# Attention over 3136 tokens in nine chunks of queries instead of seven

**Profiler page.** One profiled execution on the slowest core, in us unless ns is written; L12 is line 12 of the kernel. 1 busy time (PEld: TensorE's weight loads), 2 busy tenths in 40 slices (PEclk: granted clock), 3 DMA queues, 4 the chain that ended last, 5 costly groups with the idle time before them and its releaser, 6 DMA issues. The chain is left out here.

```text
span 950.2 us, 19446 instructions; the slowest of 8 cores (946.6 to 950.2 us)
## 1 busy us (share of the span) xinstructions
PE 868.5 (91%) x7944; PEld 328.7 (35%) x7944; DVE 697.4 (73%) x995; ACT 629.7 (66%) x1218; POOL 147.8 (16%) x136
## 2 busy tenths in 40 slices
PE   4999999798898998998999999999988998899998
PEld 3543444343433332222222222223234443333333
DVE  2678777567799998997998998960048847977776
ACT  2655565875346667887888888889966187554553
POOL 0499200008100000000000000000020001244443
PEclk9999999999799999999999999999999999999999
DMA  8000000005300000000000000000000000045443
GB/s 208 5 2 1 2 1 1 0 1 121 84 1 2 1 2 1 1 2 1 2 2 1 1 2 1 1 2 1 2 1 1 1 1 0 1 105 143 85 107 72
DMA packets 19160, 23.09 MB, mean 24 GB/s; under 512 B 9920, under 2 KB 16992, under 8 KB 18912
## 3 DMA queue, kind: packets, MB, share of 16 engines
q1 hardware_dynamic: 18272, 19.60, 8.9%
q0 software_dynamic: 512, 1.61, 0.7%
q10 hardware_dynamic: 288, 0.66, 0.3%
HBM read 16.06 MB, written 0.97 MB: 18 GB/s over the span
## 5 line engine op out<-in xcount | busy, mean ns | idle before, releaser
L1064 ACT ACTIVATE PR<-ps 128x512 f32<-128x512 f32 (+2 forms) x700 | 333.4, 636 | 95.6 <-PE ps L1026 92.7
L746 DVE TENSOR_REDUCE pmx<-ps 128x2 f32<-128x896 f32 x343 | 356.6, 1087 | 45.9 <-PE ps L734 43.2
L1026 PE MATMUL ps<-QB,KB 98*32 98x512 f16 (+2 forms) x2800 | 203.5, 362 | 13.8 <-ACT QB L779 7.2
L996 PE MATMUL ps<-PR,V 128*32 128x512 f32 (+2 forms) x1400 | 166.8, 551 | 1.1 <-ACT PR L1064 1.1
L457 DVE TENSOR_TENSOR PR<-PR 128x784 f32<-128x784 f32 x100 | 97.9, 1032 | 33.7 <-ACT PR L537 33.7
L1026 PEld LDWEIGHTS ps<-QB,KB 98*32 98x32 f16 x2800 | 62.4, 95 | 158.0 <-ACT PR L1064 101.3
L537 ACT ACTIVATE PR<-ps 128x784 f32<-128x784 f32 x100 | 75.9, 826 | 53.8 <-PE ps L412 53.3
L734 PE MATMUL ps<-G,hall 64*128 64x448 f16 x560 | 92.4, 360 | 11.9 <-DVE pmx L746 11.7
L1299 ACT ACTIVATE PR<-ps 128x448 f32<-128x448 f32 x112 | 60.7, 544 | 57.3 <-PE ps L1247 55.0
L1337 DVE TENSOR_TENSOR PR<-PR,ps 128x448 f32<-128x448 f32 x112 | 66.9, 621 | 27.3 <-ACT PR L1299 27.3
L1617 POOL TENSOR_SCALAR X<-X,par 128x392 f32<-128x392 f32 x4 | 5.1, 1285 | 454.1 <-POOLq L969 454.1
(11 more groups left out here) (226 smaller groups left out, 845.5 us busy)
## 6 DMA issues: line engine op xcount, KB each, us to landing
KB<-gate_rows SPq DMA_DIRECT2D x96, 112.0 KB, 3.1
KB<-in_w_e SPq DMA_DIRECT2D x2, 512.0 KB, 8.4
QB<-Z SPq DMA_DIRECT2D x8, 112.0 KB, 3.3
KB<-G SPq DMA_DIRECT2D x8, 112.0 KB, 3.8
xt<-in_x SPq DMA_DIRECT2D x2, 392.0 KB, 7.2
out<-V SPq DMA_DIRECT2D x7, 112.0 KB, 2.6
QB<-Z SPq DMA_DIRECT2D x8, 84.0 KB, 3.4
KB<-G SPq DMA_DIRECT2D x8, 84.0 KB, 3.4
```

Source lines behind the costliest of these rows:

```text
L746: dve.tensor_reduce(pmx[:, 2 * n:2 * n + 2, kc:kc + 1], ps[:, 3 + 2 * (g % 2):5 + 2 * (g % 2), 0:QC], AX.X, ALU.max).then_inc(max_read[g % ...
L996: mm = pe.matmul(ps[32 * h:32 * h + 32, 7, 0:w], V[:, k, 32 * h:32 * h + 32], PR[:, k % PV_SLOTS, h, 0:w], start=(k == 0), stop=(k == KT - 1))
L1026: mm = pe.matmul(ps[KEY_TILE * q:KEY_TILE * (q + 1), score_bank(i, n), 0:AWIDTHS[i]], KB[0:MROW + 2, h, keys], QB[0:MROW + 2, h, chunk(i)] ...
L1064: act.activation(PR[:, j % PV_SLOTS, h, 0:AWIDTHS[i]], ps[:, score_bank(i, n), 0:AWIDTHS[i]], ACT.Exp).then_inc(exp_ready, 1)
```

**Timings so far.**

| what | value |
|---|---|
| time, median of 3 runs (lowest to highest) | 954.23 us (951.38 to 954.5) |
| span of the profiled execution, slowest core (3) | 950.2 us |
| its own time as a run | not among the three times |
| spans of the eight cores | 946.6 to 950.2 us |
| granted TensorE clock, per core | 0.985 to 0.988 |
| PE matmul busy | 868.5 us (91%), 7944 instructions |
| DVE busy | 697.4 us (73%), 995 instructions |
| ACT busy | 629.7 us (66%), 1218 instructions |
| first and last copy of maxima to the queries (L779) | 247.5 and 640.1 us |

**Reference program.**

```python
scores = jnp.einsum('bhqd,bhkd->bhqk', q, k) * hd ** (-0.5)
...
bias = rel_bias[idx].transpose(2, 0, 1)
attn = jax.nn.softmax(scores + bias[None], axis=-1)
o = jnp.einsum('bhqk,bhkd->bhqd', attn, v).transpose(0, 2, 1, 3).reshape(B, T, D)
return o @ out_w.T + out_b
```

**Patch.** The widths of the chunks change, and the buffer PR, which other stages also use as scratch memory, is declared at its old size of 10240 columns with the attention's view of it five slots of 4 x 384 columns. The number of slots, the order of the work and the arithmetic are as before. QT, the number of 128-query tiles in the widest chunk, falls from 4 to 3, and with it the size of XM, pmx and mx.

```diff
-AWIDTHS = [192, 384, 512, 512, 512, 512, 512]
+AWIDTHS = [192] + 7 * [384] + [256]
...
-        PR = sb("PR", [128, 5, HEADS, AW])
-        prf = PR[:, :, :, :].rearrange("p a h n -> p (a h n)")
+        PV_SLOTS = 5
+        prf = sb("prf", [128, 10240])[:, :]
+        PR = prf[:, 0:PV_SLOTS * HEADS * AW].rearrange("p (a h n) -> p a h n", a=PV_SLOTS, h=HEADS)
...
-        EXP_SLOTS, PV_SLOTS = 3, 5
+        EXP_SLOTS = 3
```

**Outcome.** Change in run time: +0.79%.

The nine chunks take 960.67 us (median of 4 runs, 959.87 to 961.04) against 952.81 us (951.05 to 954.5) for the seven: ratio 1.0079, 95% interval 1.0062 to 1.0097. The kernel is 0.8% slower, 7.9 us. In some executions one die shows a lower granted clock and the time is some per cent longer; these are left out of the times in this document. The profiled execution took 960.45 us; its cores span 955.2 to 958.7 us, before 946.6 to 950.2.

A forecast was written before the change was run, and what follows sets the result against it. PE was taken to bind the 512-wide and new 384-wide chunks. After the first chunk, 399 us against 377 gave plus 22 us, the first chunk minus 2; plus 16 us was taken, so 970 us, range 958 to 983.

The forecast's parts named there:

- Direction and range: Whole kernel: slower, with chance 0.85, at 970 us, range 958 to 983.
- plus 16 us: Whole kernel: the growth chosen, between plus 22 us with minus 2 us, and a loss of about 8 us.
- each with a part that does not shrink with width: Attention: 200 more score groups and 50 more value groups carry a fixed part; score group 0.257 us at 384, 0.319 at 512.
- 0.32 us at either width: Attention: price of a maxima step, 63.5/197, the same in 384-wide and 512-wide chunks.
- the sum: Chunks after the first: 6 x 53.5 + 48 + 30 = 399 us against 377 before, plus 22 us.
- the factor 0.89: 512-wide chunk: prices sum to 76.5 us where 67.9 passed, since groups overlap; applied to 384-wide chunks, giving 53.5 us.
- "PE binds" in the 512-wide chunks: 512-wide chunks before: PE is the limit at 95% busy, DVE at 88%, 67.9 us a chunk.
- The eighth chunk, put at 48 us, and the last, at 30: New chunks: the eighth, with 24 maxima steps, about 48 us; the last, 256 wide, about 30, near ACT's pace.
- Two maxima steps less in the first chunk, minus 2 us: First chunk: two maxima steps fewer after the change, minus 2 us.
- low alternative: Attention: the factor may flatter the old width; if only unhidden time per key tile recurs, the loss is about 8 us.

**Why the time went up, and by half of what was forecast.**

The main cause: PE binds most of the attention, and nine chunks make it change more often between two kinds of matmul: those of scores and values, four side by side with 32 columns of the array each, and those of the maxima, with all 128 columns. From the second chunk on PE enters a run of maxima steps 256 times instead of 197. A run costs about 0.2 us there and back beside its steps (0.22 by the medians of the trace), so that 59 more are 12 to 13 us. Little else of PE's own work grows, since columns and maxima steps are the same in total. Read start to start among their own kind, a score group takes 0.216 us at 512 and 0.162 at 384, a value group 0.86 and 0.65, a maxima step 0.20: PE's bare work from the second chunk on, each group at these prices, is 303.0 us in both kernels.

An estimate from these figures, on core 0: 385.1 us before is 303.0 of bare work, 43.3 of changes and 38.8 of waits; 392.1 after is 303.0, 56.3 and 32.8. The changes grew by 13.0 us and the waits fell by 6.0, and PE's idle time for DVE fell from 10.5 to 1.9 us.

Runs show it in both directions. With DVE's maxima taken over half of the keys, so that DVE bound hardly anything, nine chunks took 950.66 us and seven 931.64, a loss of 19.0 us. With the maxima steps of each key tile then put side by side, from the second chunk on, the nine took 933.51 us with 171 entries instead of 256, and a regular chunk fell by 3.0 us for 14 entries less; with the steps of the seven spread, none beside another, the kernel took 950.35 us instead of 931.64 and a regular chunk rose by 3.0 us for 16 more. Not all of the 17.2 us of the first of these is the number of entries: the eighth chunk fell by 2.8 us with one entry less. The rest of the 19 us, about 7, was not tried apart. By the same estimate it is waits: a regular chunk of either width has 2.9 us beside its bare work and its changes, mostly at its end, and nine chunks hold two more of them; the eighth of nine, in which PE waits for ACT too, has 7.0 us where the sixth of seven has 4.9.

The time paid back: with full maxima the loss is 7.9 us. Halving DVE's maxima took 21.2 us off the seven chunks and 10.0 us off the nine, so 11.2 us of the loss was hidden by the new widths' relief of DVE. The second chunk had made the maxima of a chunk a third wider than itself, and fell from 63.5 to 52.0 us with the new widths; a 512-wide chunk waited for DVE too, and fell from 68.6 to 66.0 us when DVE's maxima were halved.

Point by point:

- Direction and range: slower, held. The time of 960.67 us lies in the range of 958 to 983, low in it; the change of plus 16 us was twice the measured 7.9.
- The step that failed in its reason: the prediction said that 200 more score groups and 50 more value groups are added "each with a part that does not shrink with width", and took the prices from busy time divided by count, 0.257 us a score group at 384 against 0.319 at 512, and 0.84 against 1.06 a value group. Those quotients nearly came back (0.268 and 0.84), but start to start the groups shrink in full, 0.216 to 0.162 us and 0.86 to 0.65. The fixed part belongs to the change into maxima and out, which the prediction did not count: 0.2 us for each of 59 more.
- With it failed the maxima step at "0.32 us at either width". It costs 0.20 us beside another and 0.40 alone, entry and exit taken in; its mean by busy time rose to 0.35 us, as pairs became rare. The price was read as a mean over pairs and singles, and the change altered the mix.
- The step that failed in its size: the sum. Seven chunks from the second on were put at 377 us and took 385.1, nine at 399 and took 392.1, so that plus 22 became plus 7.0; the forecast of plus 16 us was a choice below that sum. Before, the stretches that were scaled up left out most of the ends of chunks (61.4 for 63.5, 46.9 for 49.1) and the sixth chunk was taken at 65 for 67.4. After, the factor 0.89 (time passed over the sum of the prices), taken from a 512-wide chunk that waited for DVE, was laid on a 384-wide chunk that does not: 53.5 us for 52.6, six times over.
- "PE binds" in the 512-wide chunks was only mostly so: PE at 95% busy beside DVE at 88% hid 2.6 us a chunk, which halved maxima on DVE gave back.
- The eighth chunk, put at 48 us, and the last, at 30, came out at 48.7 and 28.2; the last is limited by ACT, 28.0 of 28.2 us.
- Two maxima steps less in the first chunk, minus 2 us: there are 48 in both, and it took 54.3 to 56.2 us after against 54.3 to 55.3. The 2 us did not come.
- The stretch behind attention, left out of the sum, added 1 to 3 us at a slightly lower granted clock.
- The prediction's low alternative, plus 8 us if only the unhidden time of each key tile recurs, met the number by luck: it counted neither the 13 us of changes nor the 6 us of waits that went.

The Trainium skill, page "TensorEngine Tiling (Array Packing)", section "Key Properties", says that a change of tiling mode, unlike a change of tile, drains TensorE. This trace agrees that a change costs time: a score group ahead of maxima takes 0.33 us start to start where its neighbours take 0.22, and the last maxima step 0.30 where the one ahead of it takes 0.20. Weight loads, too, start 0.14 to 0.17 us ahead of their score matmuls among their own kind and only about 5 ns ahead at a change. How the 0.2 us divides between such loads and the emptying of the array, no run here shows.

**What to carry to other kernels.**

Before a loop is cut narrower, count how often the engine at the limit changes its kind of work, not only how many instructions of each kind there are: here 42 steps in 39 runs cost as many switches as 56 steps in 40. A mean price of an instruction holds only while its neighbours stay the same, and busy time over count is no price of a group whose records overlap: read it start to start, at both widths. Where two engines stand at 95% and 88%, halve the load of the second in a run of its own before calling it free: here it hid over half of the loss, and placing the maxima steps side by side, which saved 17 us with DVE's maxima halved, saved nothing with all of them.

**What the runs showed of the hardware that was not expected.**

In the kernel of seven chunks with its maxima steps spread in all chunks, the granted clock stayed at the lower level (1.2 GHz) for 71.7 us from the start of the attention, on a core whose PE the records show busy 74.1 of 75.5 us. The same held on all eight cores. The kernel before, after the same lull of 2 us ahead of the attention, went back to the upper level (2.4 GHz) after 10.2 or 13.7 us, by core, and the undisturbed cores of all other kernels after 10 to 17 us. The first chunk took 20 us longer, as much as the largest effects under study. Only the order of its maxima steps differed, PE alternating between the two kinds of matmul 48 times instead of 27; why the clock stayed down was not tried further.

A pair of maxima matmuls, each over 64 rows of the array by 128 columns, starts within 3 ns of each other, and a step of both takes 0.20 us, about one stream of 448 columns at the upper clock level and not two.
